# Latent and head weights multiplied once, q and k parts stored one by one, and a new order of work, in a two-layer transformer kernel

## The edit

The host hands over the latent weights transposed; the product of latent and head weights is made once (`w_mm`, `w_cp`), and the projections of the second layer read the normed input directly, so the latent product per sequence (`p_lat`, `p_latc`) is gone. The rows of ones in `KS` come by DMA from one tile filled once, in place of eight fills. Each of the three parts of q and of k is stored by a unit of its own as soon as it is made, and the remainder buffer `sr` is doubled. The last two sequences use four buffers for experts' hidden values. The group code is made general (sizes per group, routed groups in the second layer possible), but the groups stay four times two sequences in the first layer; `d_h` is single instead of double, the second hidden buffer of the router lies in `r2`, and `r2` is loaded only after the last scatter. Urgencies get an offset per kind of work and sequence (`NUDGE`), and the assumed lags change.

```diff
-SHIFT = {"t": -0.12, "s": 1.02, "p": -0.35, ..., "d": 1.41, "x": 1.14, ..., "g": -0.96, ...}
-LATE = {"d": -0.05, "f": -0.22, "score": 0.12, "rowmax": 0.12, "t": 0.43, "max": 0.24, "g": 0.05, "u": 0.82, "s": -0.66}
-LAST = {"max": -0.05, "r": -0.08, "rr": -0.08, "pv": 0.15, "u": 1.18, "d": 0.19, "score": -0.02, "rowmax": -0.02, "g": -0.13}
+SHIFT = {"t": -0.11, "s": 1.11, "p": -0.35, ..., "d": 1.32, "x": 1.09, ..., "g": -0.9, ...}
+LATE = {"d": 0.03, "f": -0.28, "score": 0.02, "rowmax": 0.02, "t": 0.59, "max": 0.24, "g": -0.08, "u": 0.23, "s": -0.66, "x": 0.07}
+LAST = {"max": -1.22, ..., "u": 1.18, "d": 0.41, ..., "t": 0.82, "x": 0.66, "s": 0.21}
+NUDGE = {
+    "u": [-0.36, -1.89, -0.58, -0.27, -0.88, -1.06, -1.76, -2.15, -0.95, -0.48, -0.25, -0.96, -1.84, -1.21, -2.18, -3.29],
+    "t": [-0.17, -1.53, -1.42, -1.2, 0.26, -0.95, 0.38, 0.16, -1.89, -0.59, -0.84, -0.9, -1.72, -0.26, -4.05, -2.06],
...
-    LAG = {"PE": 0.48, "DVE": 0.31, "ACT": 0.33, "POOL": 0.25, "SP": 1.8}
+    LAG = {"PE": 0.43, "DVE": 0.26, "ACT": 0.28, "POOL": 0.2, "SP": 1.8}
...
+        table = NUDGE.get(TIED.get(family, family))
+        urgency = round(urgency, 3) + (table[i] if table and isinstance(i, int) else 0.0)
...
+    add("DVE", ("c_one",), 1.2, -1.0, [("m_one", 0)])
     for m in range(NSTK):
-        add("DVE", ("c_ks", m), 2.3, -1.0 + 0.3 * m, [("p_sub", 0, 1) if m else ("p_stats", 0)])
+        add("SP", ("c_ks", m), 0.8, 0.1 + 0.1 * m, [("c_one",)], lag=2.5)
...
-            add("SP", ("p_store", i, n), 1.9, u, [("p_lo", i, n)], lag=2.6)
+            for c, of in enumerate(("p_hi", "p_mid", "p_lo")):
+                add("SP", ("p_store", i, n, c), 0.63, u, [(of, i, n)], lag=2.6)
...
+                elif k == "w_mm":
+                    q.wait_ge(*on("ld", "w1"))
+                    open_banks(u)
+                    eng.matmul(ps(*u)[:, 0:384], w1s[:, W1["lat"]:W1["lat"] + 128], w1s[:, W1["q"]:W1["q"] + 384],
+                               start=True, stop=True).then_inc(s[k], 1)
...
-                    W, ws, src = (W0, w0s, hP) if i < NB else (W1, w1s, lat)
+                    W, ws = (W0, w0s) if i < NB else (W1, w1s)
...
-                    for a in range(2):
-                        for to, of in ((KS, d_k[i]), (QS, d_q[i])):
+                    for h in range(2):
+                        for a, to, of in ((h, KS, d_k[i]), (1 - h, QS, d_q[i])):
...
-        hx = [sb(f"hx{i}", [128, NT, D]) for i in range(2)]
+        hx = [sb("hx", [128, NT, D]), r2[:, 0:NT, :], ya, r2[:, NT:2 * NT, :]]
...
+        tt4, hd4 = tt + [wf[0][:, 0:S], wf[0][:, S:2 * S]], hd + [wf[1][:, 0:S], wf[1][:, S:2 * S]]
...
+                    old, m = dense_before(i, e), e % (4 if i >= N - 2 else 2)
```

More of the change, by code:

```diff
@@ L23 @@
 NST = 4
-NMT = 2 * (2 * S) // 128 + E - 1
-NXL = (NMT + 3) // 4
+GROUPS = ((0, 2), (2, 2), (4, 2), (6, 2))
+GMAX = max(n for _, n in GROUPS)
+MT = [2 * n * NT + E - 1 for _, n in GROUPS]
+XL = [(n + 3) // 4 for n in MT]
+LAYER = [a // NB for a, _ in GROUPS]
+UNITS = [(q, j) for q, n in enumerate(MT) for j in range(n if LAYER[q] == 0 else XL[q])]
+LOADS = [(q, L) for q, n in enumerate(XL) for L in range(n)]
+UNIT = {k: m for m, k in enumerate(UNITS)}
+LOAD = {k: m for m, k in enumerate(LOADS)}
+GROUP = {a + c: q for q, (a, n) in enumerate(GROUPS) for c in range(n)}
+FD = sum(GROUPS[-1])
+LAST0 = max(k for k in UNITS if LAYER[k[0]] == 0)
 KA, KB = 6 * DH, 6 * DH + 3
@@ L164, in settle @@
         return todo, bank, emptied, max(free.values())
[L167 to L171, removed]
+PIPE = 1.6
+WEARLY = 0.2
+SLACK, SWITCH = 0.02, 0.05
+XAT, XLEN = (2.6, 1.6), (2.0, 1.6)
+SPREAD = 2.5, 2
 T_ON_DVE = [i >= N - 2 for i in range(N)]
@@ L177, in after_t, with back, last_up, dense_before @@
     return ("t_rv" if T_ON_DVE[i] else "t_res", i)
-def last_in(m):
-    n = max(n for n in range(NB // 2 * NMT) if n % NST == m)
-    return n // NMT, n % NMT
+def back(k, n, all, at):
+    return all[at[k] - n] if at[k] >= n else (-1, 0)
+def last_up(q, L):
+    return ("x_up", q, min(4 * L + 3, MT[q] - 1), 1) if LAYER[q] == 0 else ("x_up", q, L, 0)
+def dense_before(i, e):
+    if i < N - 2 or e >= 4:
+        n = 4 if i >= N - 2 else 2
+        return (i, e - n) if e >= n else (i - 1, E - n + e)
+    return (i - 1, E - (2 if i == N - 2 else 4) + e) if e < 2 or i == N - 1 else (-1, 0)
 def plan():
@@ L243, in plan @@
         for n in range(2):
             u = i + 0.05 + 0.05 * n
-            add("PE", ("p_proj", i, n), 0.95, u, [x, ("ld", f"w{l}"), ("p_store", i - 1, n), ("p_sub", i - 1 + n, 1 - n)], opens=1)
-            add("ACT", ("p_hi", i, n), 0.49, u, [("p_proj", i, n), ("p_store", i - 1, n)])
-            add("DVE", ("p_sub", i, n), 0.6, u, [("p_hi", i, n), ("p_lo", i - 1 + n, 1 - n)], closes=[("p_proj", i, n)])
+            add("PE", ("p_proj", i, n), 0.95, u, [x] + ready, opens=1)
+            add("ACT", ("p_hi", i, n), 0.49, u, [("p_proj", i, n)] + [("p_store", i - 1, n, c) for c in range(3)])
@@ L252, in plan @@
+        add("PE", ("p_v", i), 0.95, i + 0.15, [x] + ready + [("pv", i - 3, NG - 1, 3)], opens=1)
         add("ACT", ("p_vs", i), 0.49, i + 0.15, [("p_v", i), ("c_more", 0), ("pv", i - 3, NG - 1, 3)], closes=[("p_v", i)])
@@ L254, in plan @@
             add("SP", ("stack", i, f), 2.1, i + 0.2 + 0.1 * f,
-                [("p_store", i, 0), ("p_store", i, 1), ("c_ks", (2 * i + f) % NSTK), ("bscore", i - 2, f, 1, NT - 1, 1)], lag=3.4)
+                [("p_store", i, n, c) for n in range(2) for c in range(3)] + [("bscore", i - 2, f, 1, NT - 1, 1)], lag=3.4)
         for f in range(2):
@@ L285, in plan @@
                     add("PE", ("bscore", i, f, g % 2, j, pp), 0.01 + 0.22 * n / 512 + 0.06 * (not big), u + 0.03 * pp,
-                        [("max_ld", i, f)] + exps[-2:-1] + old, mode="half", opens=2)
+                        [("max_ld", i, f)] + [("c_ks", m) for m in range(NSTK) if i == 0] + exps[-2:-1] + old, mode="half", opens=2)
                     add("ACT", ("expo", i, f, g % 2, j, pp), 0.06 + 2 * n * 0.00083, u + 0.03 * pp,
@@ L318, in plan @@
         add("DVE", ("f_idx", i), 1.1, u, [("f_top", i), ("c_more", 1)])
+        if i in GROUP:
+            q = GROUP[i]
+            first, size = GROUPS[q]
+            ends = [("r_sc", q - 1, t, c) for t in range(GROUPS[q - 1][1] * NT) for c in range(2)] if q else []
+            u = i + 2.4
+            add("DVE", ("r_keep", i), 0.25, u, [("f_idx", i)] + ([("rr_pos", q - 1)] if q else []) + ([("g_w", GROUPS[q - 1][0] - 1, NT - 1)] if q > 1 else []))
+            add("POOL", ("r_hx", i), 2.6, u, [("f_norm", i), ("t_gt", i), ("m_st", 0)] + ends[-4:])
         if big:
[L320 to L323, removed]
             for n in range(2):
@@ new lines, in plan @@
+            add("DVE", ("rr_oh", q), 0.2, u, [("r_keep", first + c) for c in range(size)])
+            add("PE", ("rr_mm", q), 0.4, u, [("rr_oh", q), ("c_more", 1)], opens=1)
+            add("DVE", ("rr_a", q), 1.25, u, [("rr_mm", q)], closes=[("rr_mm", q)])
+            add("DVE", ("rr_pos", q), 3.8, u, [("rr_a", q)] + ([("g_ga", GROUPS[q - 1][0] - 1, t, c) for t in range(NT) for c in range(2)] if q > 1 else []))
+            add("DVE", ("rr_tex", q), 1.2, u, [("rr_pos", q)] + ([("x_reg", q - 2, (MT[q - 2] - 1) // 12)] if q > 1 else []))
@@ new lines, in plan @@
+            sent = [("rr_pos", q)] * 4
+            for t in range(size * NT):
+                for c in range(2):
+                    add("POOL", ("r_sc", q, t, c), 1.28, u, [sent[-2], ("rr_pos", q), ("r_hx", first + t // NT), ("c_h", (max(MT) - 1) // 12)]
+                        + [("x_ld", q - 1, L) for L in range(XL[q - 1] if q else 0)], lag=2.1)
+                    sent.append(("r_sc", q, t, c))
+            for j in range(MT[q]):
+                h, L = j // 12, j // 4
+                l1 = LAYER[q]
+                u = i + XAT[l1] + XLEN[l1] * j / MT[q]
+                k = (q, L if l1 else j)
+                if j % 12 == 0:
+                    add("SP", ("x_reg", q, h), 1.0, u - 0.35, [("rr_tex", q)] + [("x_w",) + back(k, 1, UNITS, UNIT)], lag=0.1)
+                l2 = back((q, L), 2, LOADS, LOAD)
+                n = min(4, MT[q] - 4 * L)
+                if j % 4 == 0:
+                    add("SP", ("x_ld", q, L), 0.45, u - 0.2, sent[-4:] + [("x_turn",) + l2], lag=3.1)
+                    used = [last_up(*l2)] if l2[0] >= 0 else []
+                    add("PE", ("x_turn", q, L), 0.11 * n, u - 0.15, [("x_ld", q, L)] + used, opens=1)
+                    add("ACT", ("x_hst", q, L), 0.06 + 0.11 * n, u - 0.15, [("x_turn", q, L), ("m_st", 1)] + used, closes=[("x_turn", q, L)])
+                if l1 and j % 4 == 0:
+                    k2 = back(k, 2, UNITS, UNIT)
+                    add("SP", ("x_w",) + k, 0.5 * n, u - WEARLY, [("x_reg", q, h), ("x_dn",) + k2, ("x_dn",) + LAST0], lag=3.6)
+                    add("PE", ("x_up",) + k + (0,), 0.22 * n, u, [("x_hst", q, L), ("x_w",) + k, ("x_dn",) + k2], opens=1)
```

(163 more changed lines are left out.)

482 lines of the change are left out of this document (235 added, 247 removed), and 7 rows, old and new, of the table NUDGE.

## The computation

```python
h = _layernorm(x) * (1 + ca) + sa
x = x + ga * L0_attn(h)              # q, k, v = h @ w_qkv; softmax(q k^T * 128**-0.5) v; @ w_out + b_out
h = _layernorm(x) * (1 + cb) + sb
x = x + gb * L0_ffn(h)               # top 2 of softmax(h @ gate_w.T); sum of comb * (silu(h @ w1) * (h @ w3)) @ w2,
                                     # hidden 352, and one shared expert of hidden 192
# second layer, the same frame:
q = x @ wq_lat @ wq_heads            # wq_lat 128 x 32, wq_heads 32 x 128; k and v alike
k = x @ wk_lat @ wk_heads
v = x @ wv_lat @ wv_heads
att = where(causal, (q @ k^T) * 8**-0.5, -inf); y = softmax(att) @ v @ w_proj + b_proj
out = sum_e comb[n, e] * (square(relu(x @ W1[e])) @ W2[e])     # hidden 128, top 2 of 8
```

## Baseline

| | before |
|---|---|
| median of 3 runs | 1191.25 us |
| the profiled execution's own time | 1188.06 us |
| its span | 1185.7 us |
| PE busy | 1053.7 us (89%) |
| DVE busy | 891.5 us (75%) |
| ACT busy | 743.6 us (63%) |
| POOL busy | 410.2 us (35%) |
| mean granted clock | 0.948 |

### Its profile

The page is one execution under the profiler, slowest core; times in us unless marked ns, Lnnn a source line. Parts: engine busy times, 40 slices in busy tenths (PEclk is TensorE's granted clock), DMA queues, the critical chain, the costliest instruction groups (busy, mean ns, idle before and its releaser), DMA issues.

```text
span 1185.7 us, 22774 instructions
## 1 busy us (share of the span) xinstructions
PE 1053.7 (89%) x8372; PEld 539.5 (45%) x8372; DVE 891.5 (75%) x1809; ACT 743.6 (63%) x1235; POOL 410.2 (35%) x462
## 2 busy tenths in 40 slices
PE   4588988889899997899999998998998999999985
PEld 2121222215354454455556565656664344444454
DVE  5899888988788876796667876787666777778354
ACT  3157777677566665667665665456665676866853
POOL 2100222252123434532244424343125663333452
PEclk9569999989999999999999999998999799999998
DMA  3815253656738558448577485675733533521110
GB/s 104 188 32 128 75 135 109 185 157 170 208 96 264 185 158 225 137 132 231 169 203 223 144 255 164 179 222 160 190 116 107 113 109 83 140 62 34 57 38 18
DMA packets 114798, 169.21 MB, mean 143 GB/s; under 512 B 19248, under 2 KB 79024, under 8 KB 114688
## 3 DMA queue, kind: packets, MB, share of 16 engines
q1 hardware_dynamic: 109376, 156.49, 46.3%
q0 software_dynamic: 4736, 10.49, 3.1%
q10 hardware_dynamic: 576, 0.79, 0.2%
HBM read 109.07 MB, written 58.62 MB: 141 GB/s over the span
## 4 chain that ended last, share of the span: by engine, by line
PE 39%; DMA 21%; DVE 18%; issue 9%; ACT 6%; POOL 4%; SPq 1%; POOLq 0%; ACTq 0%; DVEq 0%
DMA gr<-d_y,pos 10%; DVE nm L873 9%; PE ps L698 9%; PE ps L681 4%; PE ps L660 4%; PE ps L759 4%; DMA d_h<-hx,pos 3%; PE ps L775 3%; PE ps L782 3%; PE ps L767 3%; ACT ES L1221 3%; DMA DR<-d_r 2%; DMA d_u<-US 2%; DMA d_m<-nmp 2%; ACT xn L1153 1%
## 5 line engine op out<-in xcount | busy, mean ns | idle before, releaser
L873 DVE TENSOR_REDUCE nm<-ps 128x2 f32<-128x1024 f32 (+3 forms) x512 | 508.3, 1016 | 89.7 <-PE ps L666 56.3
L1221 ACT ACTIVATE ES<-ps 128x1024 f32<-128x1024 f32 (+3 forms) x512 | 431.3, 863 | 178.5 <-PE ps L681 93.4
L698 PE MATMUL ps<-ES,VS 128*9 128x512 f32 (+3 forms) x2048 | 236.1, 539 | 0.8 <-DVE hdx L1057 0.5
L660 PE MATMUL ps<-KS,QS 48*128 48x512 bf16 (+3 forms) x1024 | 187.3, 365 | 39.7 <-DVE nm L873 28.8
L681 PE MATMUL ps<-QS,KS 51*128 51x512 bf16 (+3 forms) x1024 | 181.7, 354 | 24.5 <-DVE nm L873 12.9
L759 PE MATMUL ps<-hsT,wst 128*128 128x128 f32 x1104 | 152.5, 284 | 3.9 <-DVE nm L873 1.2
L759 PEld LDWEIGHTS ps<-hsT,wst 128*128 128x128 f32 x1104 | 135.6, 193 | 33.6 <-issue 29.5
L681 PEld LDWEIGHTS ps<-QS,KS 51*128 51x128 bf16 x1024 | 50.2, 94 | 190.4 <-issue 73.5
L660 PEld LDWEIGHTS ps<-KS,QS 48*128 48x128 bf16 x1024 | 50.5, 95 | 170.0 <-DVE nm L873 67.7
L1423 POOL TENSOR_TENSOR ya<-ya,yS 128x512 f32<-128x512 f32 x49 | 62.7, 1279 | 154.3 <-DVE yS L1117 154.2
L1403 POOL DMA_INDIRECT gr<-d_y,pos x64 | 66.7, 1042 | 108.4 <-DMA gr<-d_y,pos 65.8
(11 more groups left out here) (187 smaller groups left out, 1341.2 us busy)
## 6 DMA issues: line engine op xcount, KB each, us to landing
wst<-we SPq DMA_DIRECT2D x92, 576.0 KB, 5.0
d_u<-US SPq DMA_DIRECT2D x64, 256.0 KB
KS<-d_k SPq DMA_DIRECT2D x64, 192.0 KB, 5.3
QS<-d_q SPq DMA_DIRECT2D x64, 192.0 KB, 6.1
d_q<-sp SPq DMA_DIRECT2D x16, 384.0 KB, 2.8
d_k<-sp SPq DMA_DIRECT2D x16, 384.0 KB, 2.6
hs<-d_h SPq DMA_DIRECT2D x20, 256.0 KB, 3.5
d_y<-ys SPq DMA_DIRECT2D x20, 256.0 KB
```

Source lines behind the costliest of these rows:

```text
L660: mm = eng.matmul(psum[:, bank[u][a], 0:n], QS[m][r:r + KA, pr, 128 * t:128 * t + 128], KS[m][r:r + KA, pr, 0:n], start=True, stop=i < NB)
L698: mm = eng.matmul(psum[32 * a:32 * a + 9, b, q0:S], VS[i % 3][:, j, 4 * g + a, :], ES[(2 * (NT * (NG * i + g) + j) + a // 2) % NES][:, a % ...
L873: eng.tensor_reduce(nm[f][:, :].rearrange("p (a c) -> p a c", a=2)[:, :, 4 * pr + t], ps2("score", i, f, pr, t)[:, :, 0:n], AX.X, ALU.max, ...
L1221: eng.activation(ES[(2 * n + pp) % NES][:, :, 0:S - q0], ps2("bscore", i, f, g, j, pp)[:, :, 0:S - q0], ACT.Exp, scale=SC1 if i >= NB else ...
```

## A guess before measuring

The prediction took TensorE as the fullest engine, busy 742 of 800 us from 300 to 1100 us. Its terms summed as 1191.25 - 8 - 3 - 3 - 5 = about 1172 us, with a range of 1156 to 1187 us.

## Timing with the edit

Faster: a run takes 3.4% less time than it did.

The changed kernel takes 1149.84 us (median of 4 runs, 1145.54 to 1154.74) against 1190.59 us before: a ratio of 0.9656 with the 95% interval 0.9612 to 0.9701. The forecast was 1172 us, with a range of 1156 to 1187 us. The profiled span (first to last instruction of one execution) went from 1185.7 to 1149.7 us, 36.0 us less; the medians are 40.8 us apart, as the profiled execution before, 1188.06 us, was a quick one.

What follows compares the result with a forecast made beforehand.

Steps and rivals of the forecast that it cites:

- a better order fill 5 us of the idle time in the middle: Middle of the kernel: the new order of all work may fill 5 us of TensorE's idle time; no price from the trace.
- the latent product off nearly whole, 8 us: Second layer: removing 8.8 us on TensorE and 4.8 us of ScalarE copies, for one small product, saves 8 us.
- the start 3 us: Start: key-buffer fills moved to transfers give back 2 us, one store per part about 0.5 us; counted as 3 us together.
- the tail 3 us: From 1125 to 1178 us, TensorE half idle: four expert buffers let relu and square run ahead, saving 3 us.
- The other side of the forecast: Routed tiles start late in four groups, 4 us lost each, plus worse tail order: about 1196 us; chance of slower 0.07.
- The structural terms of the forecast: Savings forecast from the latent product, 8 us, the start, 3 us, and the tail, 3 us.

## Afterwards

### Why the time fell by twice what was forecast

The main cause is the new order of the work, which fits this one structure. With the change's structure and the old ordering constants the kernel took 1180.72 us, 0.9898 of the kernel before; with the new constants as well, 0.9656. So the new constants make 2.4%, some 29 of 41 us (the two intervals allow about 18 to 39 us); the change of structure made the other 12 us under the old constants (3 to 21 us).

In the profiled executions the gain is 36.0 us: TensorE is busy 6.9 us less, and idle 3.8 us less up to 300 us, 19.7 us less from there to 60 us before the end, and 5.6 us less in those 60 us.

- **The forecast let a better order fill 5 us of the idle time in the middle.** This is the step that failed. Between 300 and 1050 us TensorE's idle time fell from 55.0 to 37.2 us, 17.8 us; counted to 60 us before the end, 19.7 us. Of the 17 us by which the spans' gain exceeds the forecast of 19 us, 13 to 15 us lie here. I set 5 us with the remark that the trace gives no price; the trace did give the bound, 58 us of idle between 300 and 1100 us, and I let the range cover too little of it. With the old constants those 750 us had 56.6 us of idle time. With only the table of offsets per sequence emptied, the kernel took 1172.85 us and TensorE was idle 49.6 us there.
- **The forecast took the latent product off nearly whole, 8 us.** Right in size. With a product and a copy of the same size added again in the very same order, the span grew by 7.0 us at the same granted clock, and the second layer's projections, which began 0.7 us earlier, ended 6.6 us later. This is one profiled execution against one; the timed ratios, 0.9671 (0.9615 to 0.9727) against 0.9656, are too wide to confirm it by themselves.
- **The forecast gave the start 3 us, from fewer fills and parts stored one by one.** Right in size, 3.8 us less idle up to 300 us, but not by these edits alone: the first scores began at 29.7 instead of 33.9 us, and with the same edits under the old constants at 32.4 us, where the idle time up to 300 us stayed at 56.9 us (57.1 before). Which of the ones by transfer and the stores part by part gave how much was not run.
- **The forecast gave the tail 3 us, from four buffers for experts' hidden values.** Too small, and the reading behind it was off: TensorE was not half idle there but busy 43.4 of the last 60.4 us. In the last 60 us idle time fell from 17.0 to 11.4 us, and under the old constants, with the four buffers, only to 15.5 us. So most of this gain came with the order too. The wait between the last two output stores fell from 11.09 to 7.13 us. With four buffers it is 6.3 to 7.5 us in all the other orders but one, and with two buffers under the new constants it is 10.78 us, which speaks for the buffers; with the lags put back it is 12.82 us in spite of them. The buffers were not run alone.
- **The other side of the forecast was that late routed tiles give about 1196 us.** That did not come: TensorE waited 2.4 us in all for the scattered rows of a tile, and took up the last such tile at 830.1 us instead of 870.1 us. A time like that does come from a poor order: with the scheduler's assumed lags put back, 0.05 us each (and a tile of its own and one more wait for the remainder of the maxima), the same work took 1191.75 us, 1.0022 of the kernel before.

The structural terms of the forecast, 8, 3 and 3 us, come close to the 12 us that the structure gave under the old constants, but partly by luck: there TensorE was busy 10.1 us less, and at the start and the end together idle only 1.8 us less.

The run with the lags put back and the others say what kind of gain it is. The new constants in the old structure gave 1.0031. With the latent step handed back to the scheduler the kernel took 1177.68 us, some 18 us more than the step's own 7 us explain. Keeping the offsets of the first thirteen sequences alone gave 0.9805, of the last three alone 0.9864, of none 0.9825: the parts don't add. So the constants are not better for any structure; they give one good order, and orders drawn up near it are worse. My reading of the scheduler, not shown step by step, is that a change of 0.05 us tips a choice and all later choices shift. What a poor choice costs the trace of the 1191.75 us run does show: VectorE stood 8.9 us before the weighting of gathered rows, whose input from GpSimd came late, while a multiply whose inputs were ready at 630.2 us waited behind it until 639.6 us, and TensorE waited 8.8 us for that multiply.

The Trainium skill, "TensorE: Matmul & The Clock Gate", in the table at its head, gives VectorE, ScalarE and GpSimd strictly ordered queues; TensorE, it says, pulls weight loads ahead of products. The trace agrees for VectorE: the ready multiply did not pass the waiting instruction in those 8.9 us.

What stays open: why this order is the good one. The runs show in which stretch its idle time is missing, not which of its choices does it.

### What to carry to other kernels

Where a scheduler draws up the order of five engines, judge an edit in two ways: in the very same order (add or drop the work inside a unit) and with the order drawn up anew; here the same latent step cost 7 us in the first way and about 25 us in the second. When a change brings constants that were fitted to its own structure, price what a new order may do to the idle time of the fullest engine as a wide range, in both directions, and not as a small fixed sum; here it took a third of the middle's idle time (17.8 of 55.0 us), and with other lags nothing. Fit the constants last, since any later edit may lose them: here the whole gain of 41 us was lost with a change of 0.05 us in the assumed lags.

### What the runs showed that I had not expected

- Six orders of the changed kernel's work ran from 0.9656 to 1.0022 of the kernel before, a spread of 3.7% from order alone (shipped, early half of the offsets, no offsets, late half, old constants, old lags; the last with a tile and a wait more).
- The same products do not take the same time in each order. TensorE's 8358 product instructions were busy 1043.6 us with the old constants, 1046.8 us in the shipped order and 1061.3 us with the old lags, at mean granted clocks of 0.948, 0.954 and 0.941. Of the 40.9 us between the spans of the last two, 14.5 us are busy time. Idle time does not foretell it: it was 129.6, 102.9 and 129.3 us. Nor is the clock fixed by the order: four executions of the shipped kernel had spans of 1143.8 to 1153.0 us at clocks of 0.963 to 0.951.
- In a stretch where TensorE pauses again and again the clock stood near the lower of its two levels. The Trainium skill, "TensorE: Matmul & The Clock Gate", "What's actually happening", says that the gate passes either 1.2 or 2.4 GHz and falls back after idle time. The stretch from 34 to 75 us of the changed kernel agrees: TensorE is busy 27 of 41 us, between VectorE's row maxima, and the mean granted clock is 0.54 of full speed, near the lower level:

```profile
34.00:75.00 41.00, 27.27 (x108) 4.79 (x108) 40.40 (x44) 9.12 (x12) 0.00 (x0) 0.54 0.36 84
```
